# A two-pass graph layer on one core: v turned by VectorE, sums kept in PSUM, and a new order of the steps

## The chip, the core and the metric

The kernel runs on one core of a Trainium2 chip. The metric is the device time of one execution in microseconds, the median over several runs. All arithmetic is fp32; on TensorE each fp32 product of the program is two matmul instructions in the trace, and a transpose by TensorE is one.

## The reference, cut to what matters

```python
h = relu(layernorm(x))                      # x: 5120 x 64
u = par_u[0]*par_u[1]*(diag_u[:,None]*h[:2048] @ W_u) + h[:2048]
i = par_i[0]*par_i[1]*(diag_i[:,None]*h[2048:] @ W_i) + h[2048:]
e = concatenate([u, i])                     # 5120 x 64
H = adj @ (adj.T @ e)                       # adj: 5120 x 5120, 105 MB
out = (H - mean(H)) * rsqrt(var(H) + 1e-5) * ln_gamma + ln_beta + h
return x + out                              # mean and var over the 64 columns
```

Every entry of `adj` is used twice: once for v = adj.T @ e, once for H = adj @ v. Neither use may be left out, but both can be made from one reading of `adj`, because a panel of 512 columns of `adj` gives the 512 rows of v that belong to it, and then its share of H.

## The kernel before

`adj` is cut into ten panels of 512 columns (`PANELS`, `W`). A panel is 40 tiles of 128 rows by 512 columns (`T`), 10.5 MB, and lies in one half of `work`; the other half is being filled meanwhile by ten loads of 1 MB on SP's queue. Loads 0 to 7 of a panel hold tiles 0 to 31, loads 8 and 9 the other eight tiles. Tiles are handled in pairs (`PAIRS` = 20).

For each panel p:

- `add_pairs` (line 571) sums v on TensorE: the 64 columns of `e` stand in the array, the tile streams through, and the two halves of the panel's columns go to the two halves of the partitions of bank `v_sum[p % 2]`. A pair is eight instructions of 256 columns.
- `turn` (line 407) turns each pair in place on VectorE, in blocks of 32 x 32, as soon as TensorE has summed it.
- `take_v`, `flip_v` and `repeat_v` turn v: ScalarE copies the sums to `v_t`, TensorE transposes them (line 579) into `v_flip`, and ScalarE copies that to `v_rep` in four shifts of the four groups of 32 partitions (11 copies, lines 340 to 346).
- `wide_step` (line 600) multiplies tiles 0 to 31 by v: 128 products of 32 rows by 512 columns, four groups of rows and two halves of columns of the array at the same time, into the four banks `h_sum`. `narrow_step` (line 627) does so for tiles 32 to 39, with 256 columns.
- `take_h` (lines 418, 421) adds each step's sums into `h_acc` in SBUF on VectorE.

The order on TensorE is written out by hand: four pairs of panel p, the wide step of p-1, the other 16 pairs of p, the narrow step of p-1, the turning of v of p. VectorE's order is written out as well: `turn(p, 0, 4)`, `take_h` of the wide step, `turn(p, 4, 16)`, `take_h` of the narrow step, `turn(p, 16, 20)`. A load of panel p waits on SP's queue for the wide (or narrow) step of panel p-2 (`step_done`).

Panel 9 ends differently. Its wide step is done in two halves (`half_step`, line 614) and its narrow step last, so that the rows already summed can be finished meanwhile. `center_group` (line 671) multiplies turned sums by a centering matrix on TensorE; ScalarE squares (line 355), VectorE sums the squares (479), ScalarE takes the root (359), VectorE inverts and scales (484, 489), GpSimd multiplies by gamma and adds to the rows (280, 282), SP stores (216). The last eight tiles go through `center_fold` (line 697): one product gives the centered rows and, beside them, the centered rows times gamma; VectorE scales them (522) and adds all of them in one instruction (533), and SP stores them with one DMA (218).

Of the kernel before, what the change touches and what calls it, by code (L numbers as in the profile page):

```python
# [10 lines left out]
P = 128  # L11
EPS = 1e-5

SQ = 32
# [7 lines left out]
def build(nc, x, adj, W_u, diag_u, par_u, W_i, diag_i, par_i, ln_gamma, ln_beta, out):  # L22
# [9 lines left out]
    JB = W // P  # L32
# [7 lines left out]
    WIDE_AT = 4  # L40
    TAKE_AT = 16
    LAST_STEP = 2 * (PANELS - 1)

    with ExitStack() as ctx:
# [16 lines left out]
        v_rep = sb("v_rep", [P, G, JB, D])  # L61
        v_t = sb("v_t", [P, W // 2])
        ident = sb("ident", [P, P])

        center = sb("center", [P, P])
        center_fold = sb("center_fold", [P, 2, D])
# [16 lines left out]
        turned = v_rep[:].rearrange("p s j d -> p (s j d)").rearrange("p (b k r) -> p b k r", b=2, k=4)  # L83
# [5 lines left out]
        v_flip = bank("v_flip")  # L89
        spare = bank("spare")  # L90


        flip_bank = [h_sum[0], h_sum[1], v_sum[1], v_flip, spare]
        early = [v_sum[0], v_sum[1], spare, h_sum[3]]
        late = [h_sum[0], h_sum[1], h_sum[2], v_flip]
        fin_bank = [early[0], early[1], late[0], late[1]]
        last_bank = [late[2], late[3]]

# [35 lines left out]
        e_ready = sem("e_ready")  # L134
        pair_added = sem("pair_added")
        pair_turned = sem("pair_turned")
        v_taken = sem("v_taken")
        v_flipped = sem("v_flipped")
        v_ready = sem("v_ready")
        step_done = sem("step_done")  # L140
        h_taken = sem("h_taken")
        fin_centered = sem("fin_centered")
# [46 lines left out]
        def _(sp):  # L189
# [27 lines left out]
            sp.wait_ge(last_ready, 1)  # L217
            sp.dma_start(tiles_of(out_users, out_items, 2 * WIDE, NARROW), xr[:, 2 * WIDE:T, :]).then_inc(stored, 16)
            sp.wait_ge(stored, 16 * (2 * TAIL + 1))

        @block.gpsimd
        def _(pool):
# [8 lines left out]
            nc.gpsimd.memset(center_fold[:, 0, :], -1.0 / D)  # L231
# [4 lines left out]
            nc.gpsimd.affine_select(out=center_fold[:, 0, :], in_=center_fold[:, 0, :], compare_op=ALU.not_equal,  # L236
                                    fill=1.0 - 1.0 / D, base=0, pattern=[[-1, D]], channel_multiplier=1)
# [4 lines left out]
            nc.gpsimd.affine_select(out=center_fold[:, 0, :], in_=center_fold[:, 0, :], compare_op=ALU.not_equal,  # L242
# [478 lines left out]
```

## Time and profile before

| | |
|---|---|
| median of 3 runs | 390.94 us (390.92 to 391.34) |
| the profiled execution, its own time | 391.52 us |
| its span, first to last instruction | 389.7 us |
| mean granted clock of TensorE | 0.998 |
| busy: TensorE / VectorE / ScalarE / GpSimd | 373.7 / 289.6 / 60.0 / 39.6 us |
| read from memory / written | 106.29 / 1.31 MB |

The span is shorter than the execution's time by 1.82 us that lie around it. Busy time of TensorE overlaps between instructions on different parts of the array, and a line can stand for several steps: line 627 is the narrow step of every panel.

### The profile page before, as it was taken

The page shows a single profiled execution, that of the slowest core. Times are in us where ns is not written, and L with a number is a line of the kernel's source. Part 1 is how long each engine was busy: PE and PEld are TensorE (multiplying, and loading weights), DVE is VectorE, ACT ScalarE, POOL GpSimd, SP SyncE. Part 2 cuts the span into 40 slices and gives each one's busy share as a digit, 9 for nine tenths or more (in the row PEclk, how much of TensorE's full clock was granted, in tenths as well). Part 3 has the DMA queues.
Part 4 walks back from the last instruction along what each step waited for, and adds up shares of the span by engine and source line. Part 5 has one row for each costly group of instructions (what it writes and reads, how often), then busy time and mean ns, then how long its engine had stood idle before and what let it go on. Part 6 is the DMA issues. An engine that isn't in the chain of part 4 may idle for free.

```text
span 389.7 us, 12437 instructions
## 1 busy us (share of the span) xinstructions
PE 373.7 (96%) x5826; PEld 221.8 (57%) x5826; DVE 289.6 (74%) x339; ACT 60.0 (15%) x157; POOL 39.6 (10%) x50
## 2 busy tenths in 40 slices
PE   4997999999999999999999999999999999999992
PEld 4663456645654664466456536644664574467982
DVE  6999359965982989398569829883985799298546
ACT  5511300400040013004000400220040004002221
POOL 4746600000000000000000000000000000000055
PEclk9999999999999999999999999999999999999999
DMA  8999999995993899299759939992996699200012
GB/s 273 390 386 382 387 385 385 384 386 200 388 386 143 295 387 384 68 394 386 255 193 387 385 119 333 386 359 84 391 387 226 224 387 385 89 2 2 5 57 81
DMA packets 55603, 108.39 MB, mean 278 GB/s; under 512 B 2528, under 2 KB 3552, under 8 KB 55552
## 3 DMA queue, kind: packets, MB, share of 16 engines
q1 hardware_dynamic: 54976, 107.49, 75.6%
q8 instruction: 45, 0.74, 0.8%
q10 hardware_dynamic: 448, 0.05, 0.1%
q0 software_dynamic: 128, 0.07, 0.1%
q14 instruction: 6, 0.05, 0.0%
HBM read 106.29 MB, written 1.31 MB: 276 GB/s over the span
## 4 chain that ended last, share of the span: by engine, by line
PE 88%; SPq 6%; DMA 3%; DVE 1%; ACT 1%; issue 0%
PE v_sum L571 41%; PE h_sum L600 32%; PE h_sum L627 8%; SPq L194 5%; DMA work<-adj_dram 3%; PE h_sum L614 2%; PE v_sum L614 2%; PE v_flip L579 1%; SPq L191 1%; PE h_sum L671 1%; PE v_sum L671 1%; PE v_sum L627 0%; PE h_sum L697 0%; DVE fin L510 0%; DVE h_acc L474 0%
## 5 line engine op out<-in xcount | busy, mean ns | idle before, releaser
L407 DVE STREAM_TRANSPOSE work<-work 128x1024 f32<-128x1024 f32 x200 | 227.6, 1207 | 0.0
L571 PE MATMUL v_sum<-work,e 128*64 128x256 f32 x1600 | 178.8, 381 | 1.6 <-DMA work<-adj_dram 1.6
L571 PEld LDWEIGHTS v_sum<-work,e 128*64 128x64 f32 x1600 | 112.6, 137 | 67.1 <-issue 10.0
L600 PE MATMUL h_sum<-work,v_rep 32*64 32x512 f32 x2304 | 125.9, 589 | 0.6 <-ACT v_rep L340 0.6
L600 PEld LDWEIGHTS h_sum<-work,v_rep 32*64 32x64 f32 x2304 | 51.3, 132 | 70.5 <-issue 69.8
L421 DVE TENSOR_TENSOR h_acc<-h_sum,h_acc 128x512 f32<-128x512 f32 (+1 forms) x64 | 31.2, 550 | 72.1 <-PE h_sum L600 59.5
L332 ACT COPY v_t<-v_sum 128x256 f32<-128x256 f32 x10 | 3.7, 372 | 261.6 <-PE v_sum L571 261.6
L280 POOL TENSOR_TENSOR work<-work,gamma 128x512 f32<-128x512 f32 x4 | 5.1, 1270 | 330.5 <-DVE work L489 330.5
L627 PE MATMUL h_sum<-work,v_rep 32*64 32x256 f32 x1184 | 37.2, 377 | 0.0
L627 PEld LDWEIGHTS h_sum<-work,v_rep 32*64 32x64 f32 x1184 | 27.9, 131 | 7.0 <-issue 3.5
L346 ACT COPY v_rep<-v_flip 32x256 f32<-32x256 f32 x80 | 29.0, 363 | 1.2
L614 PE MATMUL h_sum<-work,v_rep 32*64 32x256 f32 x256 | 14.6, 376 | 0.0
L418 DVE COPY h_acc<-h_sum 128x512 f32<-128x512 f32 (+1 forms) x8 | 3.9, 551 | 10.7 <-PE h_sum L600 10.2
L614 PEld LDWEIGHTS h_sum<-work,v_rep 32*64 32x64 f32 x256 | 10.0, 131 | 1.0 <-issue 0.2
L340 ACT COPY v_rep<-v_flip 128x256 f32<-128x256 f32 x10 | 3.7, 372 | 33.2 <-PE v_flip L579 33.2
L614 PE MATMUL v_sum<-work,v_rep 32*64 32x256 f32 x128 | 7.1, 376 | 0.6 <-DVE h_acc L421 0.6
L614 PE MATMUL v_flip<-work,v_rep 32*64 32x256 f32 x64 | 7.5, 378 | 0.0
L557 PE MATMUL h_sum<-w_two,v_rep 128*128 128x128 f32 x40 | 6.6, 315 | 0.7 <-issue 0.6
L546 PE MATMUL h_sum<-ident,h_acc 128*128 128x128 f32 x8 | 2.2, 430 | 5.2 <-DVE h_acc L383 5.0
L614 PE MATMUL spare<-work,v_rep 32*64 32x256 f32 x64 | 7.1, 376 | 0.0
L259 POOL TENSOR_TENSOR xr<-xr,h_acc 128x512 f32<-128x512 f32 x5 | 6.4, 1271 | 5.2 <-DMA beta<-L_gnn_ln_beta_dram 5.2
L557 PEld LDWEIGHTS h_sum<-w_two,v_rep 128*128 128x128 f32 x40 | 5.7, 219 | 1.9 <-issue 1.5
(95 smaller groups left out, 136.1 us busy)
## 6 DMA issues: line engine op xcount, KB each, us to landing
work<-adj_dram SPq DMA_DIRECT2D x90, 1024.0 KB, 14.1
work<-adj_dram SPq DMA_DIRECT2D x20, 512.0 KB, 12.0
xr<-x_dram SPq DMA_DIRECT2D x5, 256.0 KB, 4.4
out_dram<-xr SPq DMA_DIRECT2D x8, 128.0 KB, 1.8
out_dram<-xr SPq DMA_DIRECT2D x1, 256.0 KB, 2.1
gamma<-L_gnn_ln_gamma_dram POOLq DMA_DIRECT2D x1, 32.0 KB, 5.0
beta<-L_gnn_ln_beta_dram POOLq DMA_DIRECT2D x1, 32.0 KB, 5.7
w_two<-L_gnn_W_u_dram ACTq DMA_DIRECT2D x1, 16.0 KB, 3.2
```

The costliest lines, as they stand in the source:

```text
L194: sp.dma_start(work[:, 0, 2 * u:2 * u + 2, :], tiles_of(adj_users, adj_items, 2 * u, 2)[:, :, 0:W]).then_inc(first_in[u], 16)
L259: nc.gpsimd.tensor_tensor(xr[:, chunk(c), :], xr[:, chunk(c), :], hv[:, chunk(c), :], ALU.add).then_inc(xr_step, 1)
L280: nc.gpsimd.tensor_tensor(z, z, over_tiles(gamma[:], 8), ALU.mult).then_inc(fin_gamma, 1)
L346: last = nc.scalar.copy(moved(slice(SQ * g, SQ * g + SQ), s), blocks[SQ * q:SQ * q + SQ])
L407: nc.vector.transpose(pair, pair).then_inc(pair_turned, 1)
L421: nc.vector.tensor_tensor(rows, sums, rows, ALU.add).then_inc(h_taken, 1)
L557: last = nc.tensor.matmul(h_sum[2 + c % 2][:, P * k:P * k + P], turned[:, c % 2, k, :], w_two[:, kind, :], start=True, stop=True)
L571: last = nc.tensor.matmul(v_sum[p % 2][D * h:D * h + D, 0:W // 2], e[:, t, :], work[:, p % 2, t, W // 2 * h:W // 2 * h + W // 2], start=t ...
L600: last = nc.tensor.matmul(h_sum[g][D * h:D * h + D, 0:WIDE * SQ].rearrange("d (b t r) -> d b t r", b=2, r=SQ), v_rep[SQ * g:SQ * g + SQ, s ...
L614: last = nc.tensor.matmul(banks[g][D * h:D * h + D, 0:HALF * SQ].rearrange("d (t r) -> d t r", r=SQ), v_rep[SQ * g:SQ * g + SQ, SHIFTS[n], ...
L627: last = nc.tensor.matmul(banks[g][D * h:D * h + D, 0:NARROW * SQ].rearrange("d (t r) -> d t r", r=SQ), v_rep[SQ * g:SQ * g + SQ, SHIFTS[n ...
L671: last = nc.tensor.matmul(fin_bank[m][:, P * k:P * k + P], h_acc[:, 4 * m + k].rearrange("p g r -> p (g r)"), center[:], start=True, stop= ...
```

## The change

It has six parts.

1. From panel 1 on, v is turned by VectorE (`turn_v`) in blocks of 32 x 32, straight into `v_t`. ScalarE (12 copies, `repeat_v`) and GpSimd (4 copies) put the blocks to their places in `v_rep`, which now has two halves by panel. In panel 9 VectorE takes four of ScalarE's copies. Panel 0's v is still turned by TensorE, by products with the centering matrix (`flip_first_v`).
2. The wide sums of panels 0 to 8 stay in the four banks `h_sum` and are taken once (`take_wide`).
3. The narrow step's sums go to the free halves of `v_sum` and two spare banks (`rest_sums`), and are added to `h_acc` by `take_narrow`. From panel 2 on, v is summed in two parts (8 and 12 pairs), the second in the other half of the bank, because the narrow step lies between them.
4. The order on TensorE is: eight pairs of panel p, narrow step and wide step of p-1 in one run, the other 12 pairs of p.
5. `e` is centered once, behind panel 0 (`center_e`), so that the sums need no centering in the end: the groups of panel 9 are turned by transposes (`flip_group`).
6. The last eight tiles are turned by 64-column products, one set for the squares and one, times gamma, for the rows; VectorE scales and adds them tile by tile (`last_rows`), and SP stores them in two halves.

The core of the diff:

```diff
-    WIDE_AT = 4
+    WIDE_AT = 8
+    BLOCKS = W // SQ
+    SUMS = G * PANELS
...
+        def rest_sums(p, g):
+            if p == PANELS - 2:
+                return h_sum[g][:, 0:NARROW * SQ]
+            return v_sum[g][:, W // 2:W] if g < 2 else spare[g - 2][:, 0:NARROW * SQ]
...
+        def v_part(p, h, half_d, g):
+            q = 2 * h + half_d
+            return (v_rep[SQ * g:SQ * g + SQ, p % 2, BLOCKS // 2 * h:BLOCKS // 2 * h + BLOCKS // 2,
+                          SQ * half_d:SQ * half_d + SQ], v_t[SQ * q:SQ * q + SQ])
... (SP)
-                        sp.wait_ge(step_done, 2 * (p - 2) + (1 if k < 2 * WIDE // LOAD else 2))
+                        sp.wait_ge(wide_done if k < 2 * WIDE // LOAD else narrow_done, p - 1)
...
+            for half in range(2):
+                first = 2 * WIDE + NARROW // 2 * half
+                sp.wait_ge(last_ready, NARROW // 2 * half + NARROW // 2)
+                sp.dma_start(... xr[:, first:first + NARROW // 2, :])
... (GpSimd)
+            for p in range(1, PANELS):
+                pool.wait_ge(v_turned, p)
+                at_least(pool, wide_done, p - 1)
+                at_least(pool, narrow_done, p - 1)
+                for g in range(G // 2, G):
+                    for half_d in range(2):
+                        rows, blocks = v_part(p, 1, half_d, g)
+                        at_least(pool, v_pooled, G * (p - 1) + 2 * (g - G // 2) + half_d)
+                        nc.gpsimd.tensor_copy(rows, blocks).then_inc(v_pooled, 1)
... (ScalarE)
+            def keep_v(p):
+                act.wait_ge(pair_added, PAIRS * p + WIDE_AT)
+                if p < PANELS - 1:
+                    act.wait_ge(narrow_done, p)
+                act.wait_ge(v_turned, p - 1)
+                nc.scalar.copy(v_first[:], v_sum[p % 2][:, 0:W // 2]).then_inc(v_kept, 1)
+            def repeat_v(p):
+                act.wait_ge(v_turned, p)
...
+                for g in range(G // 2 if p == PANELS - 1 else G):
+                    for half_d in range(2):
+                        rows, blocks = v_part(p, 0, half_d, g)
+                        last = nc.scalar.copy(rows, blocks)
+                last.then_inc(v_ready, 1)
+                for g in range(G // 2):
+                    ... the same for v_part(p, 1, half_d, g)
+                last.then_inc(v_ready, 1)
... (VectorE)
+            def center_e(c):
+                nc.vector.tensor_reduce(total[:, chunk(c)], e[:, chunk(c), :], AX_X, ALU.add)
+                nc.vector.scalar_tensor_tensor(e[:, chunk(c), :], over_d(total[:, chunk(c)]), -1.0 / D, e[:, chunk(c), :],
+                                               ALU.mult, ALU.add).then_inc(e_centered, 1)
+            def turn_v(p):
+                dve.wait_ge(pair_added, PAIRS * (p + 1))
...
+                rows = v_t[:].rearrange("p j c -> p (j c)")
+                if p == 1:
+                    nc.vector.transpose(rows, v_sum[1][:, 0:W // 2]).then_inc(v_turned, 1)
+                else:
+                    dve.wait_ge(v_kept, p - 1)
+                    nc.vector.tensor_tensor(rows, v_sum[p % 2][:, W // 2:W], v_first[:], ALU.add).then_inc(v_added, 1)
+                    dve.wait_ge(v_added, p - 1)
+                    nc.vector.transpose(rows, rows).then_inc(v_turned, 1)
+            def take_wide():
+                dve.wait_ge(wide_done, PANELS - 1)
+                for g in range(G):
+                    nc.vector.tensor_copy(h_acc[:, 0:WIDE, g, :], h_sum[g][:]...).then_inc(h_taken, 1)
...
+            for p in range(1, PANELS - 1):
+                ahead = WIDE_AT if p > 1 else 0
+                turn(p, 0, ahead)
+                take_narrow(p - 1)
+                turn(p, ahead, TAKE_AT)
+                turn_v(p)
                 turn(p, TAKE_AT, PAIRS)
+            turn(last_p, 0, WIDE_AT)
+            take_wide()
+            turn(last_p, WIDE_AT, TAKE_AT)
+            turn_v(last_p)
+            ... four tensor_copy of v_part(last_p, 0, half_d, g), g = 2, 3, each .then_inc(v_shared, 1)
+            turn(last_p, TAKE_AT, PAIRS)
+            take_narrow(last_p - 1)
...
+            def last_rows(half):
+                dve.wait_ge(fin_rstd, TAIL + half + 1)
+                dve.wait_ge(gamma_done, half + 1)
+                for k in range(NARROW // 2):
+                    t = NARROW // 2 * half + k
+                    row = xr[:, 2 * WIDE + t, :]
+                    nc.vector.scalar_tensor_tensor(row, gamma_bank[half][:, D * k:D * k + D], fin[:, 2, TAIL, t:t + 1], row,
+                                                   ALU.mult, ALU.add).then_inc(last_ready, 1)
... (TensorE)
+            def add_pairs(p, first, end, split):
+                if first == 0 and p == 1:
+                    pe.wait_ge(e_centered, CHUNKS)
                 if first == 0:
-                    at_least(pe, v_taken, p - 1)
+                    at_least(pe, v_taken, 1 if p > 1 else 0)
+                    at_least(pe, v_turned, p - 2)
+                    at_least(pe, h_taken, 1 if p == 1 else G * (p - 1))
+                if first == split:
+                    pe.wait_ge(v_kept, p - 1)
+                    pe.wait_ge(h_taken, G * p)
...
+            def narrow_step(p):
+                pe.wait_ge(pair_turned, PAIRS * p + PAIRS)
+                at_least(pe, v_pooled, G * p)
+                at_least(pe, v_ready, 2 * p)
...
+            flip_first_v()
+            first_wide_step()
+            narrow_step(0)
+            add_pairs(1, 0, PAIRS, PAIRS)
+            for p in range(2, PANELS):
+                add_pairs(p, 0, WIDE_AT, WIDE_AT)
+                if p < last_p:
+                    narrow_step(p - 1)
                 wide_step(p - 1)
+                add_pairs(p, WIDE_AT, PAIRS, WIDE_AT)
+            pe.wait_ge(h_taken, SUMS - G)
+            narrow_step(last_p - 1)
...
-            def center_group(m):
-                    last = nc.tensor.matmul(fin_bank[m][...], h_acc[...], center[:], start=True, stop=True)
+            def flip_group(m):
+                    last = nc.tensor.transpose(fin_bank[m][...], h_acc[...], ident[:])
...
+            pe.wait_ge(v_shared, G)
             pe.wait_ge(pair_turned, PAIRS * last_p + HALF)
+            half_step(0, early, range(BLOCKS)).then_inc(last_done, 1)
+            pe.wait_ge(h_taken, SUMS)
```

`h_taken` counts VectorE's takings of sums, four for each step.

## Rows read from the trace of the kernel before

**Rows 1.** Page: busy time, share of the span and instructions of each engine.
```profile
PE 373.7 (96%) x5826; PEld 221.8 (57%) x5826; DVE 289.6 (74%) x339; ACT 60.0 (15%) x157; POOL 39.6 (10%) x50
```
**Rows 2.** Chain of waits, one panel: start, duration, what.
```profile
52.60 17.42 PE v_sum L571 x160
70.02 3.64 PE h_sum L627 x128
73.66 0.37 PE v_flip L579 x2
74.03 3.60 PE v_sum L571 x32
77.63 13.92 PE h_sum L600 x256
91.55 13.96 PE v_sum L571 x128
```
**Rows 3.** Chain of waits, panel 9 and the tail.
```profile
340.03 13.96 PE v_sum L571 x128
353.99 3.72 PE h_sum L627 x128
...
358.55 0.45 PE v_sum L614 x4
...
367.81 1.98 PE v_sum L671 x16
```
**Rows 4.** Timeline of VectorE, four stretches: start, duration, operation, count.
```profile
28.98 13.59 DVE L407 STREAM_TRANSPOSE work<-work 128x1024 f32<-128x1024 f32 x12
...
55.17 18.13 DVE L407 STREAM_TRANSPOSE work<-work 128x1024 f32<-128x1024 f32 x16
...
340.13 2.48 DVE L421 TENSOR_TENSOR h_acc<-h_sum,h_acc 128x512 f32<-128x512 f32 x4 [7.44 <-PE h_sum L600]
...
359.07 4.61 DVE L407 STREAM_TRANSPOSE work<-work 128x1024 f32<-128x1024 f32 x4
```
**Rows 5.** Groups of VectorE by form: count, busy us, mean ns, idle before.
```profile
L421 DVE TENSOR_TENSOR h_acc<-h_sum,h_acc 128x256 f32<-128x256 f32 x32 | 11.3, 417 | 12.6 <-PE h_sum L627 12.6
...
L474 DVE TENSOR_TENSOR h_acc<-v_sum,h_acc 128x128 f32<-128x128 f32 x4 | 1.0, 280 | 0.0
```
**Rows 6.** Timeline of ScalarE: copies of v, panel 9.
```profile
359.20 3.00 ACT L346 COPY v_rep<-v_flip 32x256 f32<-32x256 f32 x8
```
**Rows 7.** Groups of GpSimd, 30 to 46 us, beside VectorE's turnings.
```profile
L259 POOL TENSOR_TENSOR xr<-xr,h_acc 128x512 f32<-128x512 f32 x5 | 6.4, 1271 | 5.2 <-DMA beta<-L_gnn_ln_beta_dram 5.2
L274 POOL TENSOR_TENSOR center_fold<-center_fold,gamma 128x64 f32<-128x64 f32 x1 | 0.3, 330 | 0.0
```
**Rows 8.** Busy time by stretch; the last three are granted clock, DMA share, GB/s.
```profile
52.60:70.00 17.40, 17.40 (x169) 11.38 (x168) 17.23 (x18) 0.00 (x0) 0.00 (x0) 1.00 1.05 385
```
**Rows 9.** Page: DMA issues of the stores, KB each, us from issue to landing.
```profile
out_dram<-xr SPq DMA_DIRECT2D x8, 128.0 KB, 1.8
out_dram<-xr SPq DMA_DIRECT2D x1, 256.0 KB, 2.1
```
**Rows 10.** Timeline of TensorE: four transposes and what follows them.
```profile
14.68 0.66 PE L546 MATMUL v_flip<-ident,h_acc 128*128 128x128 f32 x4
15.26 1.95 PE L571 MATMUL v_sum<-work,e 128*64 128x256 f32 x16
```
**Rows 11.** Timelines of GpSimd and SP at the end.
```profile
385.04 1.26 POOL L282 TENSOR_TENSOR xr<-xr,work 128x512 f32<-128x512 f32 x1
...
386.33 0.81 SPq L216 DMA_DIRECT2D out_dram<-xr  x2
387.18 0.45 SPq L218 DMA_DIRECT2D out_dram<-xr  x1
```
**Rows 12.** Busy time by stretch behind TensorE's last product: TensorE first, granted clock third last.
```profile
384.10:388.00 3.90, 0.00 (x0) 0.00 (x0) 2.31 (x6) 0.78 (x3) 2.12 (x2) 1.00 0.39 129
388.00:389.70 1.70, 0.00 (x0) 0.00 (x0) 0.00 (x0) 0.00 (x0) 0.00 (x0) 0.51 0.45 166
```

More of the change, by code:

```diff
@@ L419, in take_h @@
                     else:
-                        dve.wait_ge(h_taken, G * (step - 1))
                         nc.vector.tensor_tensor(rows, sums, rows, ALU.add).then_inc(h_taken, 1)
@@ new lines, in wide_sums, with first_wide_step @@
+            def wide_sums(p, g, j, first, end):
+                for h in range(2):
+                    last = nc.tensor.matmul(
+                        h_sum[g][D * h:D * h + D, 0:WIDE * SQ].rearrange("d (b t r) -> d b t r", b=2, r=SQ),
+                        block_of(p, g, j), wide_rows(p, h, g, j), start=p == 0 and first, stop=p == PANELS - 2 and end)
+                return last
+            def first_wide_step():
+                pe.wait_ge(pair_turned, WIDE)
+                for n, s in enumerate((0, 2, 1, 3)):
+                    pe.wait_ge(v_moved, n + 1)
@@ new lines, in half_step @@
+            def half_step(b, banks, blocks):
+                for j in blocks:
+                    if b == 0 and j % (BLOCKS // 2) == 0:
+                        pe.wait_ge(v_ready, 2 * last_p - 1 + j // (BLOCKS // 2))
+                    if b == 0 and j == BLOCKS // 2:
+                        pe.wait_ge(v_pooled, G * last_p)
+                    for g in range(G):
+                        for h in range(2):
+                            last = nc.tensor.matmul(
+                                banks[g][D * h:D * h + D, 0:HALF * SQ].rearrange("d (t r) -> d t r", r=SQ),
+                                block_of(last_p, g, j), rows_of(last_p, WIDE * b + HALF * h, HALF, g, j),
+                                start=j == 0, stop=j == BLOCKS - 1)
+                return last
@@ new lines, in rest_step @@
+            def rest_step(banks, blocks):
+                for k in blocks:
+                    for g in range(G):
+                        for h in range(2):
+                            j = BLOCKS // 2 * h + k
+                            last = nc.tensor.matmul(
+                                banks[g][D * h:D * h + D, 0:NARROW * SQ].rearrange("d (t r) -> d t r", r=SQ),
+                                block_of(last_p, g, j), rows_of(last_p, 2 * WIDE, NARROW, g, j),
+                                start=k == 0, stop=k == BLOCKS // 2 - 1)
@@ L690, in _, with last_product @@
-            center_group(2)
-            center_group(3)
-            narrow_step(last_p, early, range(2, G)).then_inc(step_done, 1)
+            rest_step(early, range(4))
+            pe.wait_ge(h_taken, SUMS + 2 * G)
+            flip_group(2)
+            flip_group(3)
+            rest_step(early, range(4, BLOCKS // 2)).then_inc(last_done, 1)
+            def last_product(bank, half, a):
+                for k in range(NARROW // 2):
+                    last = nc.tensor.matmul(bank[:, D * k:D * k + D],
+                                            h_acc[:, WIDE + NARROW // 2 * half + k].rearrange("p g r -> p (g r)"),
+                                            fold[:, a, :], start=True, stop=True)
+                return last
@@ L700, in _ @@
-                last.then_inc(fin_centered, 1)
+                pe.wait_ge(h_taken, SUMS + G * (2 + half + 1))
+                last_product(last_bank[half], half, 0).then_inc(fin_flipped, 1)
+            for half in range(2):
+                last_product(gamma_bank[half], half, 1).then_inc(gamma_done, 1)
 INPUTS = ['x', 'adj', 'L0_gnn_W_u', 'L0_gnn_diag_u', 'L0_gnn_par_u', 'L0_gnn_W_i', 'L0_gnn_diag_i', 'L0_gnn_par_i',
```

285 lines of the change are left out of this document (138 added, 147 removed).

## The prediction

> **What bounds the kernel now.** I read the busy shares first: TensorE is at work for 96% of the span [rows 1], so the question is what stands between its instructions. The chain of waits answers it. From the first wide step on, the chain stays on TensorE, panel after panel, without a hole [rows 2]: narrow step 3.64, turning of v 0.37, four pairs of the next panel 3.60, wide step 13.92, the other 16 pairs 13.96, together 35.49 us. VectorE, ScalarE and the DMA queue wait for TensorE, not the other way round. So in the steady panels only TensorE's own instructions, the cost of going from one kind to the next, and any new wait of TensorE count. The chain leaves TensorE only behind panel 9: 0.84 us from the end of the last narrow step (353.99 + 3.72) to the first half step at 358.55, then two groups of centering products of 1.98 us each [rows 3], then the hand-to-hand work of the last rows.
>
> I write E for the end of a wide step and A for the moment at which a panel's 20 pairs are summed.
>
> **1. The turning of v leaves TensorE.** Eight turnings (panels 1 to 8) at 0.37 go: -2.96 us. The ninth lies in the 0.84 us ahead of the first half step. There VectorE also took the narrow sums before TensorE could write over them; now the narrow step writes banks that the half step doesn't need, so the two follow each other: -0.84.
>
> What replaces it must be ready when the next narrow step begins. In a steady panel TensorE has from E 96 instructions of sums (12 pairs) and then 64 (8 pairs of the next panel). By 160 in 17.42 us [rows 2], 0.109 each, A is E + 10.45 and the narrow step could begin at E + 17.42. VectorE turns 16 pairs in 18.13 us, 1.13 each [rows 4]. The eight that it must do first, begun when the first pair is summed (E + 0.97), end at E + 10.1; so turn_v starts just behind A. The addition of the two halves is a 128x256 tensor_tensor of 0.417 us [rows 5]. A turning of 128x256 doesn't stand in the trace: below, nothing is cheaper than the 0.28 of 128x128 [rows 5]; above, the 1.13 of 128x1024 [rows 4]; I take 0.42, since the size is that of the addition. With some 0.1 for waits, v is turned at E + 11.5. Then:
> - VectorE still owes four pairs, 4.61 us [rows 4]: E + 16.1.
> - ScalarE owes twelve 32x256 copies. Eight took 3.00 us from PSUM [rows 6], 0.375 each: 4.5, E + 16.0. They now read SBUF; they stay hidden up to 0.49 each.
> - GpSimd owes four, each behind a wait for the one before. It has 5.9 us, 1.48 each with its wait. Nearest rows: 0.33 for a 128x64 product, 1.27 for a 128x512 one [rows 7]; between them by size, 0.73, so some 3.3 us for four with waits.
>
> All three lie inside E + 17.42, with 1.3 us left; I cost the hand-over at nothing. At the upper turning of 1.13 VectorE would end at E + 16.8: still covered.
>
> **2. Panel 1 is tighter.** Its 20 pairs run in one piece. The first wide step ends about 0.25 us later than at 52.60, because turning and centering v in one takes real products, two instructions each: two more instructions at 1.98 / 16 = 0.124 [rows 3]. The narrow step follows until 56.5. Before panel 1 may start, VectorE has to take one bank of the narrow sums: 0.10 from the end of a wide step to VectorE's start (340.03 [rows 3] against 340.13 [rows 4]), 0.42 for the copy, 0.05 back: +0.57. TensorE sums from 57.05 to 74.5 and eight pairs of panel 2 until 81.4. VectorE finishes its four copies at 58.0, 16 turnings at 76.15, v at 76.65, four more pairs at 81.3; ScalarE ends at 81.2. They just arrive: I take +0.1, bounds 0 and 1.2 (twelve copies at 0.1 more).
>
> **3. Centering e once** puts ten VectorE instructions of 128x512 behind panel 0's turnings, which end at 28.98 + 13.59 = 42.6 [rows 4]. Even at 1.13 each, the price of twice that size, they end at 53.9, and panel 1 wants them at 56.5. The first wide step and narrow step hide them: 0.
>
> **4. Narrow and wide in one run.** A panel's sums cost 3.60 + 13.96 = 17.56 where they are cut by a turning and a narrow step, and 17.42 in one piece [rows 2]. Now they are cut once, by the narrow step on one side and the wide step on the other, and the eight first pairs follow sums of the same form. I leave 0.02 for the remaining cut: -0.12 in each of eight panels, -0.96. Bounds: 0, if the changes of form cost the same in their new places, and -1.1. The additions that VectorE loses (wide sums into SBUF) were hidden and give nothing.
>
> The loads of a panel now begin at E and their first pairs are wanted at E + 10.45. That is late against before (18 us: 13.96 + 3.64 + 0.37), but the last panel's loads are through by then (27 us at the rate below, in a cycle of 35). A pair is 0.52 MB; at 385 GB/s [rows 8] one lands each 1.36 us, the first some 2 us after its issue, as the stores do [rows 9]. So the eighth lands at about E + 13 and is wanted at E + 16.5, the first at E + 3.4 against E + 10.45.
>
> **5. A new wait at panel 9.** The second part of each panel's sums waits for `h_taken` at 4p. For panels 2 to 8 that is the taking of the narrow sums, long done. For panel 9 there is no narrow step ahead of the wide step, so the count of 36 is reached only by take_wide, which itself waits for that wide step. TensorE stands still for 0.10 + four 128x512 copies out of PSUM in 2.48 (the same four rows as additions took 2.48 from 340.13 [rows 4]) + 0.05: +2.63. In the kernel before, these 2.48 us were hidden by panel 9's sums. Queued behind the waiting instruction are all of TensorE's tail and, with its pairs, VectorE's turnings.
>
> Sum up to the first half step: +0.25 -2.96 -0.84 -0.96 +0.57 +0.1 +2.63 = -1.2 us. Behind A of panel 9, v is shared out in 2.6 us (ScalarE four copies, VectorE four) under the narrow step's 3.64: 0.
>
> **6. The tail.** Two groups of eight centering products (1.98 us, 16 instructions each [rows 3]) become eight transposes of one instruction. Four of these took 14.68 to 15.26, 0.58 [rows 10], and two 0.37 [rows 2]: 0.105 for each further one, so eight in 1.0: -0.95 twice, -1.9. Both are followed by chains (squares, sums, scales) that TensorE's next steps don't catch up with, so the shift is handed on. The last rows lose a long addition and gain eight short ones. But the end hangs on GpSimd and SP: GpSimd's last addition ended at 386.30, SP issued two stores from 386.33 and the last from 387.18 [rows 11]. GpSimd moves up by 1.9; SP has one issue more (+0.4), and the last store is 128 KB, 1.8 us, not 256 KB, 2.1 [rows 9]: -0.3. VectorE's eight additions, at most 0.28 each [rows 5] behind two reciprocals, fit into the 1.3 us that SP needs for the three earlier issues, give or take 0.3. Tail: -1.8.
>
> **Sum.** -1.2 -1.8 = -3.0 us. The profiled execution took 391.52 us (span 389.7 and 1.82 around it): 388.5 profiled. The median of the runs is 0.58 below that execution: 387.9 us.
>
> **Rivals.**
> - *GpSimd's copies are slow (other side).* They shift partitions, and no row shows that. From TensorE's view the narrow steps of panels 2 to 8 stall by 4c - 5.9, that of panel 1 by 4c - 4.75, c being one copy with its wait. The gain is gone at 32c = 49, c = 1.53 us. Against it: a two-input product of twice the columns takes 1.27. At c = 1.9 it costs 14.7 us: 402.6. Chance 0.09.
> - *Panel 9's copies get into each other's way.* VectorE and GpSimd copy SBUF to SBUF side by side there. If each VectorE copy (0.33) waits for a GpSimd copy (0.73 to 1.27), v is shared at A + 5.3 to A + 7.4, and the half step waits 1.6 to 3.8 us: 389.5 to 391.7. For the turnings the trace speaks against any such blocking: GpSimd's additions beside VectorE's turnings took 1.27 [rows 7], as at the end without them [rows 11]. Chance 0.10. The Trainium skill, "SBUF — State Buffer", section "Who interferes with whom", says that VectorE and GpSimd share one port pair, which an fp32 copy from SBUF to SBUF on VectorE can take for its whole duration while the other engine blocks; by it this rival comes true in panel 9, and nothing happens at the turnings, which agrees with the rows.
> - *The clock falls during the wait of panel 9.* At the very end TensorE had stopped by 384.1; its granted clock was still 1.00 (2.4 GHz) in the stretch up to 388 and fell to half behind it [rows 12]. A wait of 2.6 us is shorter than those 3.9. If it fell all the same, the 10.45 us of sums behind it would double at most: 398. Chance 0.02. The Trainium skill, "TensorE: Matmul & The Clock Gate", Part 1, calls the slow clock the resting state, to which idleness returns TensorE; the row agrees as far as it goes.
> - *The cuts cost what they did, and panel 1 is late*: +0.9 and +1.1, 389.9. Chance 0.11.
>
> **How the numbers follow.** The forecast (387.0 to 389.2) gets 0.68. All cases but the first, the third and the worse half of the second end below 390.2. The prediction is 387.9; the range 386.8 to 391.0 goes from 1 us better (panel 9's wait shared with other work, the shorter last product carried through) to the middle of the second rival. A difference of 0.2%, 0.8 us, is about what a measurement of this kernel can tell from no change. Faster by more: 0.81; within: 0.08; slower: 0.11.
>
> **What would show it.** In the profile after: no turning of v on TensorE but the first; panels 2 to 8 at 35.0 us each, without waits ahead of the narrow steps; one hole of about 2.6 us behind the last wide step, ended by take_wide; a hole of 0.6 ahead of panel 1; transposes of 1.0 us in the tail. Wrong would be: waits for GpSimd's or ScalarE's copies ahead of each narrow step, a wait ahead of the first half step, or wide and narrow steps that are themselves slower.

## The result: 1.5% slower, and the profile after

The changed kernel took 396.84 us (median of 4 runs, 394.46 to 399.55) against 391.14 us for the kernel before beside it: ratio 1.0146, interval 1.0078 to 1.0215. The forecast of 387.9 us was missed, the time lies outside the range of 386.8 to 391.0, and the sign is wrong. The profiled execution is the longest of the four: 399.55 us, span 397.5, mean granted clock 0.983.

From the page of the kernel after: the busy shares, to be read against [rows 1], and one of the DMA queues (packets, MB, share of 16 engines' span).

```profile
PE 377.9 (95%) x5810; PEld 238.2 (60%) x5810; DVE 285.8 (72%) x343; ACT 65.5 (16%) x161; POOL 54.7 (14%) x86
...
q8 instruction: 45, 0.74, 0.8%
```

TensorE has 16 matmul records fewer than before, is busy 4 us longer, and the span is 7.8 us longer. Busy shares don't say why. The chain of waits of the kernel after does (start, duration, what), beside [rows 2, 3]:

```profile
39.00 14.12 PE h_sum L724 x256
...
56.41 1.41 issue
...
58.49 0.67 issue
59.16 26.08 PE v_sum L693 x224
85.24 0.38 PE v_sum L756 x4
...
88.88 1.68 PE h_sum L724 x20
90.56 0.65 issue
...
104.32 17.42 PE v_sum L693 x160
121.74 0.38 PE v_sum L756 x4
...
125.38 13.73 PE h_sum L724 x256
139.11 17.42 PE v_sum L693 x160
...
195.52 2.56 PE h_sum L724 x44
198.08 0.79 issue
...
232.99 0.94 issue
...
349.36 2.69 issue
352.06 12.27 PE v_sum L693 x96
364.32 3.64 PE h_sum L756 x128
367.96 0.19 PE v_sum L771 x4
...
389.01 2.01 PE h_sum L849 x16
391.03 3.43 PE v_sum L849 x16
```

Three things stand in it.

*The sums are what was forecast, the run of narrow and wide step is not.* Twenty pairs take 17.42 in one stretch everywhere. In panel 2 the run from 121.74 to 139.11 takes 17.37: 3.64 for the narrow step and 13.73 for the wide one. The seven runs of panels 1 to 7, taken the same way, take 19.08, 17.37, 17.93, 19.22, 19.37, 17.38 and 17.94 us: 6.7 us over seven times 17.37. Inside three of them (90.56, 198.08, 232.99) stand rows "issue", time in which TensorE waited for nothing that the profile shows. One more such hole, of 1.41, lies in panel 0's narrow step at 56.41. The rows of 0.67 (58.49) and 2.69 (349.36) have the same label, but stand where the code waits for `h_taken`; the label alone doesn't tell the two apart. The three named holes are 2.38 of the 6.7 us; where the rest is lost the chain doesn't name, and the count below finds it.

*The list comes back every fourth panel* (panels 1 and 5 are 1.7 and 2.0 over; 2 and 6 nothing; 3 and 7 0.6; 4, which has no partner, 1.85). The work of all seven is the same, so something else with a period of its own passes along it.

*The wait of panel 9 is there, 2.69, and the 12 pairs behind it took 12.27 us*, where 96 of 160 instructions of a 17.42 us stretch would take 10.45. The 28 pairs behind the two holes at 56 to 59 took 26.08 instead of 24.39 (224 times 17.42 / 160). Both times the granted clock fell. Stretches of the kernel after (us, busy time and count of each engine, granted clock, DMA share, GB/s):

```profile
58.00:60.00 2.00, 1.33 (x18) 0.70 (x14) 1.37 (x4) 0.00 (x0) 0.00 (x0) 0.93 1.06 388
60.00:62.00 2.00, 2.00 (x12) 1.42 (x10) 1.29 (x2) 0.00 (x0) 0.00 (x0) 0.50 1.05 386
62.00:64.00 2.00, 2.00 (x16) 1.51 (x14) 1.56 (x2) 0.00 (x0) 0.00 (x0) 0.72 1.06 388
...
352.00:354.00 2.00, 1.94 (x16) 1.51 (x18) 0.82 (x1) 0.00 (x0) 0.00 (x0) 0.82 0.03 8
354.00:356.00 2.00, 2.00 (x12) 1.39 (x10) 1.67 (x2) 0.00 (x0) 0.00 (x0) 0.50 0.00 0
356.00:358.00 2.00, 2.00 (x18) 1.58 (x16) 1.65 (x2) 0.00 (x0) 0.00 (x0) 0.83 0.00 0
```

The clock went to 0.50 (1.2 GHz) when TensorE was already at work again. In the first three rows it stood there for 0.28 + 2.00 + 1.12 = 3.4 us (0.07, 0.50 and 0.28 of 2 us missing, at half speed), from 59.72 on; in panel 9 for as long, from 353.28 (0.18, 0.50 and 0.17 of 2 us). Each time 1.7 to 1.8 us were lost. A third fall, at 390.81, stands at the end: TensorE had waited 1.3 us for VectorE ahead of its last products, and these ran at half clock. From their start at 389.01 to the end of the span it is 8.5 us; in the four traces below in which the clock stayed up there it is 7.9.

### The profile page after: what moved, and what is told of

It is laid out like the page before. It is cut to its first block, busy times and chain, and to the rows that moved or that the text cites. A ratio compares the mean times of both kernels' runs of the same rounds, so it can differ in the third digit from the quotient of the medians.

```text
span 397.5 us, 12513 instructions
## 1 busy us (share of the span) xinstructions
PE 377.9 (95%) x5810; PEld 238.2 (60%) x5810; DVE 285.8 (72%) x343; ACT 65.5 (16%) x161; POOL 54.7 (14%) x86
## 4 chain that ended last, share of the span: by engine, by line
PE 87%; SPq 5%; DMA 3%; issue 2%; DVE 1%; ACT 0%; DVEq 0%
PE v_sum L693 41%; PE h_sum L724 32%; PE v_sum L756 7%; SPq L225 5%; DMA work<-adj_dram 3%; PE h_sum L771 2%; PE v_sum L771 2%; PE h_sum L756 1%; PE spare L756 1%; PE v_sum L849 1%; SPq L222 1%; PE h_sum L849 1%; PE v_sum L782 0%; DVE fin L595 0%; PE v_sum L826 0%
## 5 line engine op out<-in xcount | busy, mean ns | idle before, releaser
L693 PEld LDWEIGHTS v_sum<-work,e 128*64 128x64 f32 x1600 | 119.9, 139 | 66.8 <-issue 11.9
L724 PE MATMUL h_sum<-work,v_rep 32*64 32x512 f32 x2304 | 130.0, 588 | 2.9 <-issue 2.4
L724 PEld LDWEIGHTS h_sum<-work,v_rep 32*64 32x64 f32 x2304 | 59.3, 132 | 68.0 <-issue 63.0
L412 ACT COPY v_rep<-v_t 32x256 f32<-32x256 f32 x68 | 27.4, 403 | 247.0 <-DVE v_t L501 209.1
L320 POOL COPY v_rep<-v_t 32x256 f32<-32x256 f32 x36 | 14.4, 399 | 306.7 <-DVE v_t L501 271.1
L756 PE MATMUL v_sum<-work,v_rep 32*64 32x256 f32 x512 | 30.1, 377 | 1.4 <-issue 1.4
L756 PE MATMUL spare<-work,v_rep 32*64 32x256 f32 x512 | 29.6, 377 | 0.0
L756 PEld LDWEIGHTS v_sum<-work,v_rep 32*64 32x64 f32 x512 | 20.0, 132 | 7.5 <-DVE work L487 2.3
L756 PEld LDWEIGHTS spare<-work,v_rep 32*64 32x64 f32 x512 | 19.6, 131 | 0.0
L417 ACT COPY v_rep<-v_t 32x256 f32<-32x256 f32 x36 | 14.5, 402 | 0.5
L771 PE MATMUL h_sum<-work,v_rep 32*64 32x256 f32 x256 | 7.4, 376 | 0.0
L771 PE MATMUL v_sum<-work,v_rep 32*64 32x256 f32 x128 | 7.1, 374 | 0.0
L771 PE MATMUL spare<-work,v_rep 32*64 32x256 f32 x128 | 7.1, 374 | 0.0
```

The lines of the kernel that those rows point to most:

```text
L320: nc.gpsimd.tensor_copy(rows, blocks).then_inc(v_pooled, 1)
L412: last = nc.scalar.copy(rows, blocks)
L417: last = nc.scalar.copy(rows, blocks)
L693: last = nc.tensor.matmul(part[D * h:D * h + D], e[:, t, :], work[:, p % 2, t, W // 2 * h:W // 2 * h + W // 2], start=t in (0, 2 * split), ...
L724: last = nc.tensor.matmul(h_sum[g][D * h:D * h + D, 0:WIDE * SQ].rearrange("d (b t r) -> d b t r", b=2, r=SQ), block_of(p, g, j), wide_row ...
L756: last = nc.tensor.matmul(rest_sums(p, g)[D * h:D * h + D].rearrange("d (t r) -> d t r", r=SQ), block_of(p, g, j), rows_of(p, 2 * WIDE, NA ...
```

## What the holes are: a count of instructions

The idea that I went to test came from the row q8 of the page. TensorE has 5810 + 5810 = 11,620 instructions, matmuls and weight loads. Of the two queues named "instruction", q8 brought 45 packets of 16 KB (0.74 MB / 45): about 258 instructions each; I take 256. If TensorE's program comes in blocks of 256 through the same 16 DMA engines that load `adj`, a hole should stand only at multiples of 256 instructions. Stretches of the kernel after, from one resumption to the next (PE and PEld counts are the first two in brackets):

```profile
57.82:91.20 33.38, 32.07 (x382) 23.99 (x383) 31.42 (x32) 5.21 (x13) 1.58 (x4) 0.95 0.97 355
91.20:198.87 107.67, 106.88 (x1657) 60.69 (x1658) 76.11 (x80) 15.62 (x39) 4.75 (x12) 1.00 0.77 278
198.87:233.93 35.06, 34.12 (x510) 20.89 (x510) 23.24 (x26) 5.21 (x13) 1.58 (x4) 1.00 0.78 283
```

765, 3315 and 1020 instructions: 3, 13 and 4 times 256 are 768, 3328 and 1024. The rest are waits and the like, which TensorE's queue handles itself and which these stretches leave out. In the trace's list of TensorE's instructions, which has 65 of them, the four holes stand behind 1217, 1985, 5313 and 6337 instructions, exactly 768, 3328 and 1024 apart, each 193 over a multiple of 256. The same count finds what the chain doesn't name: beside the kernel with the loads taken away (below), instruction by instruction, TensorE falls behind in panels 3 and 7 as well, by 0.5 to 0.6 us each and at instructions 4289 and 8641, again 193 over. Some 6.1 of the lost 6.7 us enter within a few instructions of such borders, 0.4 more at the end of panel 4's run. The period fits too: a panel is 160 + 128 + 256 matmuls and as many weight loads, 1088 instructions or 4.25 blocks, so the border of a block moves by about 32 matmuls from panel to panel and is nearly back every fourth (behind 20 wide matmuls in panel 1, behind 10 in panel 5).

How long a block lasts depends on what it holds: 128 matmuls are 13.9 us of sums (0.109 each), 6.9 us of the wide step, 3.6 of the narrow step. Rows of the three kinds, from the trace's list of instruction packets and of TensorE's instructions cut into 256 (first column: border at which a block begins; then the start, duration and end of the next 16 KB packet, counted from that border; last: when the following block begins):

```
                border   packet starts   took    ends   next block begins
after            51.94        +3.28      1.09   +4.37        +5.88   hole
after            85.65        +3.12      1.09   +4.20        +5.55   hole
after           192.95        +3.45      1.09   +4.54        +5.92   hole
after           228.53        +2.81      1.05   +3.86        +5.40   hole
before          282.94        +1.51      1.10   +2.62        +4.00
after (tail)    365.86        +0.52      1.28   +1.80        +3.44
loads away       83.61        +0.76      1.46   +2.22        +3.88
```

At each hole TensorE goes on 1.3 to 1.5 us after the packet's end. The packet itself is as quick with busy DMA engines as with idle ones; what grows is the time until its turn. Borders are those of the instructions as they ran; TensorE's queue can be ahead of that, so a packet's start is good to a microsecond or two. The kernel before, counted in the same grid, has blocks of 4.0 to 5.1 us under the same load and no hole in its chain: the packets of those blocks began 0.9 to 2.0 us behind the border, and its shortest block went on 1.4 us behind the packet's end, with nothing to spare. It was close to the edge without showing it. The two versions of it below that have parts 5 and 6 alone do show it: one hole each, of 0.17 and 0.21 us, both behind instruction 8129. In all twelve traces of this case, from 45 to 350 us, there are 22 holes of over 0.15 us where the program asks for no wait, and every one of them stands 193 over a multiple of 256.

The rival theory: TensorE waits for operands (turned pairs, copies of v, a PSUM bank), and the profile hides the releaser. Then the holes keep their places in the work, whatever is put ahead of them in the program, and go when those engines have more time.

## Experiments

Each ratio is to the kernel before, timed beside it on the same chip.

**The loads taken away.** Left out: from panel 2 on, a load brings 64 of its 512 columns, so most of `adj` is not read.

```diff
+                wide = W if p == 1 else 64
-                sp.dma_start(work[:, p % 2, LOAD * k:LOAD * k + LOAD, :],
-                             tiles_of(...)[:, :, W * p:W * p + W]
+                sp.dma_start(work[:, p % 2, LOAD * k:LOAD * k + LOAD, 0:wide],
+                             tiles_of(...)[:, :, W * p:W * p + wide]
```

> Leaves out most of the loading: from panel 2 on, a load brings 64 of each tile's 512 columns, so the sums are made from old data; every instruction of the engines stays. Theory A (TensorE's instructions arrive late when the narrow and the wide step stand in one run, because their blocks of 256 instructions queue behind the loads of adj): the holes in the runs of panels 1 to 7 close, each run takes 17.4 us instead of up to 19.4, the hole near 56 us, with panel 1's full loads, stays; about 6.6 us less than the profiled 399.55, so 390 to 393. Theory B (the runs wait for v, for copies of ScalarE or GpSimd, or the banks shared by two sums slow them down): loads play no part, holes and time stay, 394 to 400.

One execution: 391.3 us. The chain of this kernel:

```profile
86.87 13.73 PE h_sum L725 x256
...
121.66 13.73 PE h_sum L725 x256
...
340.68 2.69 issue
343.37 12.27 PE v_sum L694 x96
```

All wide steps behind a narrow one take 13.73, and the panels follow each other by 34.79. TensorE's, VectorE's and ScalarE's work is unchanged, so they were not what TensorE waited for; the loads were. Nor do the loads slow the instructions themselves: 17.42 and 13.73 are the same with them and without. From 83 us to panel 9's wait packets began between 1.8 us ahead of a border and 1.1 behind it, and blocks of 3.5 and 3.9 us passed without a hole. One expectation missed: panel 1's loads were left whole so that the hole at 56 would stay, and it shrank to 0.23, at the same border. It varies: 1.41 and 1.15 in the profiles of the change and of the next but one kernel below, 0.23, 0.50 and 1.41 in three with spread narrow steps. The clock fell behind panel 9's wait here too (12.27).

**The narrow step spread over the wide one**, in panels 1 to 7: the same products, a round of eight narrow ones behind two of every three wide rounds, so that no block holds only short instructions.

```diff
+                for j in range(BLOCKS):
+                    for g in range(G):
+                        last = wide_sums(p, g, j, False, j == BLOCKS - 1)
+                    if j % 3 != 2 and k < BLOCKS // 2:
+                        narrow = narrow_sums(p, k)
+                        k += 1
...
-                    narrow_step(p - 1)
-                wide_step(p - 1)
+                    mixed_step(p - 1)
```

> The narrow step's eight rounds are spread over the first twelve of the wide step's sixteen, panels 1 to 7; the same instructions in the same run. Theory A (late instruction blocks): the quickest 256 instructions then take 5.7 us instead of 3.6, about what a block needs to arrive under load (5.4 to 5.9 in the trace), so 6.6 us of excess in the seven runs shrink to under 2: 391 to 393, and the holes that are left stand 256 instructions or a multiple apart. Theory B (waits for v, or shared banks): nothing gained, 394 to 400. Should each change between 512 and 256 columns cost 0.1 us, 16 changes in each of seven runs would add 11 us.

391.34 us (10 runs, 389.93 to 393.91), ratio 1.0013 (0.9985 to 1.0042): 5.5 us less than the change as it was (396.84, the kernel before at 391.14 and 391.15 beside them; the four runs of the change spread over 5 us, so this gain is good to some 3 us). In its profiled execution, of 389.93, the sums of panels 2 to 8 follow each other by 34.79 four times in six; the other two took 35.79 and 35.13, with one named hole of 0.42, at a border of 256 again:

```profile
100.71 17.42 PE v_sum L693 x160
...
135.50 17.42 PE v_sum L693 x160
...
200.78 0.42 issue
...
342.12 2.69 issue
```

The runs fall in two groups: five from 389.9 to 390.8 with mean clocks of 0.996 to 1.000, five from 391.9 to 393.9 with 0.986 to 0.990. In the profiled one the clock stayed at 1.00 behind the same 2.69 us of waiting:

```profile
345.00:347.00 2.00, 2.00 (x21) 1.57 (x20) 1.06 (x1) 0.00 (x0) 0.00 (x0) 1.00 0.03 8
```

**The wait of panel 9 taken away.** The second part of panel 9's sums goes to a bank half that `take_wide` doesn't read, so it needn't wait for it.

```diff
-                    pe.wait_ge(h_taken, G * p)
+                    pe.wait_ge(h_taken, G * min(p, PANELS - 2))
```

> Panel 9's second part of sums waits for h_taken at 32, the narrow sums that lie in its banks, and no longer for take_wide. By the prediction's step 5 the wait of 2.63 us goes; where the clock fell behind it, 3.4 us at half speed (1.7 us) go as well; VectorE turns panel 9's pairs 1.6 us later and may give 0.2 back: 2.4 to 4.1 us less than the changed kernel, 392.5 to 394.5. If the wait was hidden by the tail: no difference.

393.41 us (4 runs), ratio 1.0062 (1.0047 to 1.0077): 3.4 less than the median with the wait. Its chain:

```profile
334.09 13.92 PE h_sum L724 x256
348.01 10.51 PE v_sum L693 x96
```

No hole, and 10.51 for the 12 pairs: the wait and the slow clock behind it went together. The holes at 56, in panel 4 and in panel 5 stayed.

**32 instructions ahead of everything.** Sixteen transposes of the identity in panel 0 do nothing for the result and move every later instruction by 32 in TensorE's program.

```diff
+                if c == 1:
+                    for n in range(16):
+                        nc.tensor.transpose(h_sum[0][:, 0:P], ident[:], ident[:])
```

> The changed kernel with 16 transposes more of the identity (32 instructions, read by nothing) in panel 0, while TensorE waits for loads. Theory A (blocks of 256 instructions arrive late): every hole comes 32 instructions earlier in the program: in panel 4's run not behind 44 wide matmuls but behind 28, in panel 5's not behind 10 but inside the narrow step. Theory B (the work of that place waits for something): holes at the same places in the runs. Time 394 to 400 by both.

One execution: 398.64 us. The chain around panel 4's hole and in panel 5:

```profile
195.82 1.70 PE h_sum L724 x28
197.52 0.95 issue
...
232.59 1.64 issue
```

Panel 4's hole moved from behind 44 wide matmuls to behind 28, which is 16 matmuls and their 16 weight loads; panel 5's moved into the narrow step. Panel 1's, which stood behind 20 wide matmuls, now stands behind 4, and panel 3 has a named hole (0.33, behind instruction 4289). A wait for an operand would have stayed with its instruction. With the loads' run above this settles it: TensorE waits for its own program.

**The end alone, on the kernel before** (parts 5 and 6: `e` centered once, transposes, last rows tile by tile).

```diff
+            for c in range(CHUNKS):
+                center_e(c)
...
+                if first == 0 and p == 1:
+                    pe.wait_ge(e_centered, CHUNKS)
```

> The kernel before with the change's parts 5 and 6 alone: e centered once, groups turned by transposes, last rows by 64-column products, scaled and added tile by tile, two stores. Prediction's step 6: -1.8 us, with +0.25 for the first turning: about 389.4 against 390.9. Rival: the tail gives nothing because VectorE's eight short additions take its place: 390.9 to 391.3.

403.89 us (4 runs), ratio 1.0326 (1.0308 to 1.0343): a mistake of mine that measured something else. The order of before asks for panel 1's first zero pairs ahead of the first wide step, and the wait went with them. Its chain shows VectorE on TensorE's path, and the first wide step at a fallen clock:

```profile
24.57 18.05 DVE work L419 x16
42.62 0.58 DVE stat L410
...
49.12 0.70 DVE e L412
49.87 15.67 PE h_sum L620 x256
```

Ten centering instructions take 7.2 us (42.62 to 49.82) when nothing hides them; with the turnings ahead TensorE stood still for 10.8. With the wait only where pairs follow:

```diff
-                if first == 0 and p == 1:
+                if first == 0 and end > 0 and p == 1:
```

> As the kernel before with the change's parts 5 and 6 alone, but the wait for the centered e stands ahead of panel 1's sums and no longer ahead of the first wide step. Prediction's steps 3 and 6: centering is hidden behind the first wide step, the first turning costs +0.25, the tail gives 1.8: 389.4. Rival: the tail gives less, since TensorE's wait there (1.26 us ahead of the last product in the changed kernel) stays and the last product, then a second one, run behind it: 390.5.

390.57 us (10 runs), ratio 0.9976 (0.9967 to 0.9985): -0.9 us where -1.55 was expected. From the first half step to the end of the span it took 29.5 us, before 31.15 (358.55 to 389.7): -1.65, as forecast. In the profiled execution the beginning gave 0.95 of it back: the first wide step ended at 53.55, not 52.60. 0.28 of that is the first turning by products (0.73 instead of 0.45); the rest is a later start, since panel 0's last load landed at 36.68, not 36.02. Whether the change has a part in that is not shown.

**Both mends together**: spread narrow steps and no wait in panel 9.

> The spread narrow step of panels 1 to 7 and panel 9's wait for 32 together. If the two losses are separate, both gains add up: 391.3 for the spread alone, less 2.4 for the wait and up to 1.7 for a clock that no longer falls there: 387.3 to 389. If the wait was hidden or its place is taken by the late turnings of panel 9: 390 to 391.

388.32 us (4 runs, 387.95 to 388.88), ratio 0.9921 (0.9905 to 0.9937).

**Panel 0's narrow step spread too**, over the last twelve rounds of the first wide step:

```diff
+                        if n > 0 and i % 3 != 2:
+                            narrow = narrow_sums(0, 2 * (i // 3) + i % 3)
...
-            narrow_step(0)
```

> As the one before, and panel 0's narrow step spread over the last twelve rounds of the first wide step too. The wait of 0.67 us ahead of panel 1 goes, because VectorE takes the narrow sums beside the last wide round, and so does the hole near 57 us (1.41 us in the profile after) with the clock's fall behind it, where they come: 0.6 to 3 us less than the one before, 386 to 388, and less spread between runs. If that hole and that wait were hidden by panel 1's loads: the same time as the one before.

387.07 us (6 runs, 386.18 to 388.97), ratio 0.9899 (0.9877 to 0.9922). The hole at 56 and the wait ahead of panel 1 are both gone, since `take_narrow` is through earlier. What is left in the chain is 0.26 at a border, a wait of 0.26 for panel 1's v, and last products at a fallen clock. The named 0.26 is again only part of what is lost at borders: the sums follow each other by 35.68, 35.15 and 34.97 in panels 4, 5 and 7, 1.4 us over 34.79.

```profile
199.12 0.26 issue
...
376.11 2.47 PE h_sum L876 x16
378.58 3.43 PE v_sum L876 x16
```

**TensorE kept busy ahead of the last products**, eight idle transposes:

```diff
+            for n in range(8):
+                nc.tensor.transpose(last_bank[0][:, 0:P], ident[:], ident[:])
```

> The fully spread kernel with eight transposes of the identity (read by nothing) ahead of the last products, where TensorE waits 1.26 us for VectorE. Theory: in executions in which the clock falls behind that wait, the last products take 2.4 and 3.4 us instead of 1.1 each, and the end comes up to 1.9 us later; with TensorE at work in the wait the clock stays up: 386.2, the lowest of the kernel without them, with less spread between runs. If the slow products are hidden by ScalarE's and VectorE's chain, or the transposes hold the last product up: 387 to 388.

386.72 us (4 runs, 386.17 to 387.52), ratio 0.9890 (0.9871 to 0.9909). In its profile the clock is still 1.00 while the last products run (they end at 380):

```profile
378.00:380.00 2.00, 1.92 (x18) 1.78 (x16) 1.33 (x7) 0.86 (x3) 1.92 (x2) 1.00 0.39 131
```

From the last products to the end of the span this trace has 8.0 us; four others in which the clock stayed up there have 7.9, four in which it fell 8.5 to 9.0. So a fall costs 0.6 to 1.1 us there, not the 1.9 expected at most. The 0.35 us against the run before it is inside the spread of both; the two are not told apart. It is the lowest median of all versions, 4.7 us under the kernel before.

**TensorE kept busy in panel 9's wait**, on the kernel with spread narrow steps: 20 idle transposes into `v_sum[0]` ahead of the wait.

> The kernel with the spread narrow step of panels 1 to 7 and panel 9's wait for take_wide still in it, with 20 transposes of the identity in that wait. The wait stays (2.6 us); theory: its runs of 392 to 394 with a granted clock of 0.986 to 0.99 come from the clock's fall behind that wait (3.4 us at half speed), those of 390 to 391 had none; with TensorE at work in the wait most runs take 389.9 to 391. If the clock falls elsewhere: the same spread, 390 to 394.

391.04 us (12 runs, 389.58 to 394.26), ratio 0.9999 (0.9977 to 1.002). Nine of twelve runs are below 391.6, but runs of 392.35, 393.45 and 394.26 remain. In its profile the transposes filled 2.33 us of the wait and the 12 pairs behind took 10.58. But the change with 32 instructions ahead also took 10.58 there, behind an unfilled wait, and the mean clock doesn't order these runs (0.992 in the shortest, 0.998 in one of 392.35). Inconclusive: the clock can fall at other places too, the hole at 56 varies (1.41 in this profile, 0.23 in that without transposes), and this doesn't separate them.

## Why the prediction was wrong, step by step

**Step 1 held.** No turning but the first, and no wait ahead of the narrow steps of panels 2 to 8: each narrow step begins where the sums end. From the page and a timeline of panel 9 (ScalarE's and GpSimd's copies of v; then VectorE's four in panel 9):

```profile
L412 ACT COPY v_rep<-v_t 32x256 f32<-32x256 f32 x68 | 27.4, 403 | 247.0 <-DVE v_t L501 209.1
L320 POOL COPY v_rep<-v_t 32x256 f32<-32x256 f32 x36 | 14.4, 399 | 306.7 <-DVE v_t L501 271.1
```
```profile
365.30 1.61 DVE L574 COPY v_rep<-v_t 32x256 f32<-32x256 f32 x4
```

GpSimd's copy takes 0.40, not 0.73, and ScalarE's 0.40, under the bound of 0.49. So the first rival (c at 1.53 or more) is out. The second came true in its mechanism and not in its price. In panel 9 VectorE's four copies took 0.285, 0.376, 0.429 and 0.425 us and GpSimd's four, from 365.33 on, 0.516, 0.397, 0.395 and 0.398. Alone, or beside VectorE's turnings in the panels before, GpSimd's took 0.39 to 0.40. Each VectorE copy but the first ended 0.15 us behind the end of a GpSimd copy, in four traces alike: the copies made each other wait. The price was some 0.4 us for VectorE (1.61 for the four, of which the first took 0.285) and 0.1 for GpSimd, not 1.6 to 3.8, and the narrow step of 3.64 hides it: the half step begins at 367.96, where the narrow step ends. The 0.84 us ahead of it are gone. The rule of the Trainium skill, "SBUF — State Buffer", section "Who interferes with whom", that such a copy on VectorE and an instruction of GpSimd can shut each other out, whichever began first, agrees with these durations.

**Step 2 held**: the wait ahead of panel 1 was 0.67 (0.57 forecast). The hand-over in panel 1 (+0.1) cost nothing in this profile, in which the slow clock behind these holes had made TensorE late, and 0.24 to 0.26 in the seven others of this order in which the clock stayed up there.

**Step 3 held**: centering is hidden at no cost; uncovered it is the 7.2 us shown above.

**Step 4 failed, and it is the cause.** I priced the run of narrow and wide step by what its instructions last and looked for losses at the changes of form alone. A panel without holes takes 34.79, even 0.2 under the 35.0 forecast, since a wide step behind a narrow one takes 13.73 instead of 13.92. But I took TensorE's instructions to be there when wanted. Put in one run, 3.6 us of narrow step and the wide step let the program be used up faster than it came past the loads: +6.7 us in panels 1 to 7, +1.41 in panel 0, where the narrow step also follows a wide one. In the kernel before, the narrow step stood between sums, the slowest consumers of instructions, and got through. The step of the prediction that failed is this one: the supply of instructions was put at nothing without a reason, and it cost 8.1 us. I never set instructions against microseconds, though 11,652 of them and their queue stood on the page of before.

**Step 5 held in its size and missed what follows.** 2.69 against 2.63. But I gave the clock's fall a chance of 0.02, because a stop of 3.9 us at the very end of before had gone by at full clock [rows 12]. In the profiled execution it fell after 2.69 us of waiting and after 1.41 + 0.67, at +1.8 and +1.7, and after 1.3 at the end. The step of the reasoning that failed: one sight of a longer stop without a fall was taken as a bound. The Trainium skill, "TensorE: Matmul & The Clock Gate", Part 1, calls the slow clock the state to which idleness returns TensorE; these rows agree, and show besides that the return is seen after TensorE has resumed.

**Step 6 held, with two misses that cancel**: from the first half step to the end 29.5 us instead of 31.15, -1.6 (forecast -1.8). That includes the 0.6 us of the third fall of the clock, which the prediction didn't have; with the clock up, in the kernel with spread narrow steps, the same way takes 29.0 (359.04 to 388.0), -2.2. A group of eight transposes took 1.02 (1.0).

Put together for the profiled execution: 388.5 forecast, holes +6.7 and +1.4, clock +1.7 and +1.8, shorter wide steps -1.3 (7 times 0.19): 398.8, against 399.55. The rest is small change: 0.3 at the start (the first wide step ended at 53.12, not 52.85), 0.2 in the tail, 0.2 outside the span. Without the two clock terms the sum gives 395.3; of the other three runs the one with a mean clock of 1.000 took 394.46. With the cause mostly and both waits wholly removed the same design gives 387.07 us. My sum without the waits of panels 9 and 1 would be 387.9 - 2.63 - 0.57 = 384.7; of the 2.4 that are missing its trace shows 1.4 at the borders in panels 4, 5 and 7, 0.26 ahead of panel 1's v, and 0.9 at the end, which took 30.3 us (354.80 to 385.1) and not 29.35, at a fallen clock. The shorter wide steps work the other way, and the rest was not separated.

Open: what decides that a packet of instructions waits 0.9 or 3.8 us for its turn under the same load; and why the clock falls behind a wait of 1.3 to 2.7 us in some executions and not in others.

## What to carry to other kernels

When short instructions are put together, count instructions per microsecond and compare with how fast the program arrives under the loads of that stretch: here a block of 256 could take 5.4 to 5.9 us to follow, so blocks that last 3.5 to 5.4 us without the loads starved TensorE. Holes that the profile puts down to nothing and that return at a fixed count of instructions point to this; spreading the short instructions among long ones took most of it away without any change of the work. A wait of 2 to 2.7 us on a busy TensorE cost another 1.7 to 1.8 us here where the clock fell behind it.

## What was not expected of the hardware

- TensorE's program arrives in 16 KB packets on a DMA queue of its own, 1.1 us each, that stand behind the data loads: with 385 GB/s of loads a packet began up to 3.9 us behind the border of its block, in the kernel without most of the loads at most 1.1.
- In the profile of the change the granted clock fell to 0.50 when TensorE had been at work again for 0.6, 1.2 and 1.8 us, behind waits of 2.1, 2.7 and 1.3 us; the first two times it stayed there for 3.4 us.
- A 32x256 copy to other partitions takes GpSimd 0.40 us, as long as ScalarE.
- Copies of VectorE and GpSimd from SBUF to SBUF at the same time waited for each other: 0.38 to 0.43 us instead of 0.285 on VectorE.
